# Graph attention over edge lists: scoring, maxima, weighing and finish of a batch run one iteration later

## The edit

Scores move from one iteration behind the indices to two, maxima, less_max, weigh and aggregate from two to three, and finish from three to four. The loops get one more iteration. eq gets three buffers, valid four, and the semaphores of the gathers three in turn. The transposes into OQ (turn) of batches from 3 on come after aggregate of batch k-3 on TensorE, and their copies (one_hots) after sums_out on ScalarE, because the OQ places are still in use until then. Blocks, tiles, operations, and the ring's size stay. The diff:

```diff
@@ -505,13 +505,13 @@
         wd = sbl("wd", [P, plan.word_room])
         wi = sbl("wi", [P, UK], I32)
         cand = sbl("cand", [P, UK * BITS], I32)
-        valid = sbl("valid", [P, 3, UK])
+        valid = sbl("valid", [P, 4, UK])
         mid = sbl("mid", [P, U])
         half_n = sbl("half_n", [P, U])
         part = sbl("part", [P, max(len(b) * b[0][4] for b in plan.batches)])
         place = sbl("place", [P, max(plan.size[k] * max(1, plan.steps(k)) for k in range(plan.nb))])
         slot_q = sbl("slot_q", [P, SIZE])
-        eq = sbl("eq", [P, 2, SK], BF16)
+        eq = sbl("eq", [P, 3, SK], BF16)
         sq = sbl("sq", [P, RING, H])
         jq = sbl("jq", [P, 5, SIZE])
         e = sbl("e", [P, RING, H])
@@ -559,7 +559,7 @@
         mid_ready, near_ready = sem("mid_ready"), sem("near_ready")
         none_ready, dnone_ready = sem("none_ready"), sem("dnone_ready")
         sel_read, sel_done, oqt_done, oq_ready, idx_ready = sem("sel_read"), sem("sel_done"), sem("oqt_done"), sem("oq_ready"), sem("idx_ready")
-        gathered = [sem(f"gathered{b}") for b in range(2)]
+        gathered = [sem(f"gathered{b}") for b in range(3)]
         e2_ready, rowe_done, max_ready, mback_done = sem("e2_ready"), sem("rowe_done"), sem("max_ready"), sem("mback_done")
         d_ready, p_ready, g_ready, agg_done = sem("d_ready"), sem("p_ready"), sem("g_ready"), sem("agg_done")
         ag_ready = sem("ag_ready")
@@ -571,10 +571,10 @@
         oq_n = [0]
         for k in range(NBT):
             oq_n.append(oq_n[-1] + -(-plan.size[k] // 8))
-        gat_need, tot = [], [0, 0]
+        gat_need, tot = [], [0, 0, 0]
         for k in range(NBT):
-            tot[k % 2] += 16 * plan.size[k]
-            gat_need.append(tot[k % 2])
+            tot[k % 3] += 16 * plan.size[k]
+            gat_need.append(tot[k % 3])
         NWH = sum(len(tile_rows(wh_table, t, t + 4)) for t in range(0, T, 4))
         POINTS = 4
         POOL_LN = T // 8 - 1
@@ -670,10 +670,10 @@
                 pool.wait_ge(summed, g)
 
             pool.wait_ge(wh_stored, 16 * NWH)
-            for k in range(NBT + 3):
-                tl = plan.tiles(k - 3)
+            for k in range(NBT + 4):
+                tl = plan.tiles(k - 4)
                 if tl:
-                    pool.wait_ge(var1_ready, 2 * (k - 3))
+                    pool.wait_ge(var1_ready, 2 * (k - 4))
                     g = slice(tl[0], tl[-1] + 1)
                     ch.step(nc.gpsimd.tensor_tensor(rstd[:, g], veps[:, g], half[:, g], ALU.pow))
                     nc.gpsimd.tensor_tensor(bias[:, g], bias[:, g], rstd[:, g], ALU.mult).then_inc(rstd1_ready, 1)
@@ -686,7 +686,7 @@
                         n = plan.block0[k] + b
                         pool.indirect_dma_start(G[:, plan.at[k] + b, :], None, wh_table,
                                                 bass.IndirectOffsetOnAxis(ap=idx[:, n:n + 1], axis=0)
-                                                ).then_inc(gathered[k % 2], 16)
+                                                ).then_inc(gathered[k % 3], 16)
 
         @block.scalar
         def _(act):
@@ -800,25 +800,25 @@
                     act.dma_start(rows, rows_h).then_inc(h1_stored, 16)
 
             sum_words_to(words_done(-1, POINTS - 1))
-            for k in range(NBT + 3):
-                elus(k - 3)
-                diagonals(k - 2)
+            for k in range(NBT + 4):
+                elus(k - 4)
+                diagonals(k - 3)
                 if k < NBT:
                     distances(k)
                 sum_words_to(words_done(k, 0))
-                exponentials(k - 2)
-                if k < NBT:
-                    one_hots(k)
+                exponentials(k - 3)
                 sum_words_to(words_done(k, 1))
                 if k == 1:
 
                     act.wait_ge(wh_stored, 16 * NWH)
                     act.wait_ge(mean_done, 1)
                     nc.scalar.copy(mwh[:, 0:D], ps[:, 7, 0:D]).then_inc(mean_ready, 1)
-                sums_out(k - 2)
+                sums_out(k - 3)
+                if k < NBT:
+                    one_hots(k)
                 sum_words_to(words_done(k, 2))
-                if k <= NBT:
-                    h1_out(k - 3)
+                if k <= NBT + 1:
+                    h1_out(k - 4)
                 sum_words_to(words_done(k, 3))
             h1_out(NBT - 2)
             h1_out(NBT - 1)
@@ -960,25 +960,28 @@
                     pe.wait_ge(dnone_ready, t + 1)
                     nc.tensor.matmul(ps[:, 6 + t % 2, 0:D + H], dnone[:, t - tl[0], :], mwh[:, :], start=False, stop=True).then_inc(agg_done, 1)
 
-            for k in range(NBT + 2):
+            for k in range(NBT + 3):
                 if k < NBT:
                     offsets(k)
-                max_back(k - 2)
+                max_back(k - 3)
                 if k < NBT:
                     select(k)
+                if k < 3:
                     turn(k)
                 if k == 0:
                     means()
                 pack_to(words_free(k, 0))
                 pack_to(words_free(k, 1))
-                if k == NBT:
-                    aggregate(k - 2, slice(0, 3))
-                    scores_by_row(k - 1)
-                    aggregate(k - 2, slice(3, None))
+                if k == NBT + 1:
+                    aggregate(k - 3, slice(0, 3))
+                    scores_by_row(k - 2)
+                    aggregate(k - 3, slice(3, None))
                 else:
-                    aggregate(k - 2)
-                    if 0 <= k - 1 < NBT:
-                        scores_by_row(k - 1)
+                    aggregate(k - 3)
+                    if 3 <= k < NBT:
+                        turn(k)
+                    if 0 <= k - 2 < NBT:
+                        scores_by_row(k - 2)
                 pack_to(words_free(k, 3))
 
         @block.vector
@@ -1106,7 +1109,7 @@
                         need(m)
                 yield
                 need(n)
-                vk = valid[:, k % 3, 0:nu * K].rearrange("p (u k) -> p u k", u=nu)
+                vk = valid[:, k % 4, 0:nu * K].rearrange("p (u k) -> p u k", u=nu)
                 yield from apart(V.tensor_scalar(vk, Xk[:, :, 0:K], float(C), None, ALU.is_ge))
                 mark(V.tensor_copy(Xk[:, :, K + 2], rown[:, :].broadcast_to([P, nu])))
                 if steps:
@@ -1143,7 +1146,7 @@
                 m = mark(V.tensor_scalar(half_n[:, 0:nu], Xk[:, :, K + 1], 0.5, None, ALU.mult))
                 if plan.free_after[k] >= 0:
 
-                    dve.wait_ge(agg_done, plan.tiles(plan.free_after[k])[-1] + 1)
+                    dve.wait_ge(mback_done, plan.free_after[k])
                 yield
                 need(n)
                 yield from apart(V.tensor_copy(Xh[0][:, :, 0:own], Xk[:, :, 0:own]))
@@ -1176,7 +1179,7 @@
                     n = mark(V.tensor_tensor(kq[:, ub], qpos[:, 0:unit[5]], meta[:, ub, 0], ALU.subtract))
                 yield
                 need(n)
-                eqk = eq[:, k % 2, 0:S * K].rearrange("p (b k) -> p b k", b=S)
+                eqk = eq[:, k % 3, 0:S * K].rearrange("p (b k) -> p b k", b=S)
                 pr = prod[:, 0:S * K].rearrange("p (b k) -> p b k", b=S)
                 slot = kq[:, bl]
                 if steps:
@@ -1206,10 +1209,10 @@
 
                 K, S = plan.batches[k][0][3], plan.size[k]
                 at = slice(plan.at[k], plan.at[k] + S)
-                dve.wait_ge(gathered[k % 2], gat_need[k])
+                dve.wait_ge(gathered[k % 3], gat_need[k])
                 yield from apart(V.tensor_tensor(e[:, at, :], sq[:, at, :], G[:, at, D:D + H], ALU.add))
                 yield from apart(V.scalar_tensor_tensor(out=e[:, at, :], in0=e[:, at, :], scalar=ALPHA, in1=e[:, at, :], op0=ALU.mult, op1=ALU.max))
-                eqk = eq[:, k % 2, 0:S * K].rearrange("p (b k o) -> p b k o", b=S, o=1).broadcast_to([P, S, K, H])
+                eqk = eq[:, k % 3, 0:S * K].rearrange("p (b k o) -> p b k o", b=S, o=1).broadcast_to([P, S, K, H])
                 ek = e[:, at, :].rearrange("p b (o h) -> p b o h", o=1).broadcast_to([P, S, K, H])
                 V.tensor_tensor(E2[:, 0:S * K * H].rearrange("p (b k h) -> p b k h", b=S, k=K), eqk, ek, ALU.mult
                                 ).then_inc(e2_ready, 1)
@@ -1223,7 +1226,7 @@
                     V.tensor_scalar(none[:, g], sums[:, g], C * (C - 1) / 2 * WORD, None, ALU.is_le).then_inc(none_ready, 1)
                 batch = plan.batches[k]
                 nu, K = len(batch), batch[0][3]
-                vk = valid[:, k % 3, 0:nu * K]
+                vk = valid[:, k % 4, 0:nu * K]
                 yield from apart(V.tensor_scalar(vk, vk, -1.0, BIG, ALU.add, ALU.mult))
                 dve.wait_ge(rowe_done, k + 1)
                 emk = em[:, 0:nu * K, :]
@@ -1321,29 +1324,29 @@
 
             take_words(-1, POINTS - 1)
 
-            for k in range(NBT + 3):
+            for k in range(NBT + 4):
                 new = k < NBT
```

(26 more changed lines are left out.)

## The computation

```python
def layer0(h, adj, W, a):                 # 4 heads of 32
    Wh = (h @ W).reshape(N, H, D)
    e = s_src[:, None, :] + s_dst[None, :, :]          # sums of Wh with halves of a
    e = jnp.where(e >= 0, e, ALPHA * e)
    e = jnp.where(adj[:, :, None] > 0, e, NEG_INF)
    attention = jax.nn.softmax(e, axis=1)
    return jax.nn.elu(jnp.einsum('ijh,jhd->ihd', attention, Wh).reshape(N, H * D))

x = x + layer0(relu(layernorm(x)), adj, W, a)
h = relu(layernorm(x))
x = x + max_over_neighbours(h, adj)       # 0 where a row has no neighbour
```

## Where the time went without the edit

| | |
|---|---|
| median of 3 runs | 521.98 us (517.84 to 525.8) |
| profiled execution, its span | 522.36 us, 520.7 us |
| busy PE, DVE, ACT, POOL | 357.9, 367.4, 224.5, 332.8 us |
| first gather of edge_max (L1398) starts | 326.68 us |

### Profiler output for the unedited kernel

How to read it: one execution, slowest core, us unless ns; L and a number is a source line. 1 busy time by engine, 2 the same in 40 slices (tenths; PEclk the granted TensorE clock), 3 DMA queues, 4 the chain that set the end, 5 groups by cost and what they waited for, 6 DMA issues and landing times. The chain is left out here.

```text
span 520.7 us, 9162 instructions
## 1 busy us (share of the span) xinstructions
PE 357.9 (69%) x2522; PEld 261.5 (50%) x2522; DVE 367.4 (71%) x1433; ACT 224.5 (43%) x721; POOL 332.8 (64%) x359
## 2 busy tenths in 40 slices
PE   0928675758898879895658552567766767677564
PEld 0824142535664747474648552345654555455443
DVE  6995985799697769798777765456565566565652
ACT  0652040321425253626245044456565566555651
POOL 6964435444767664777777602677777777777770
PEclk9967677889888888796858687587688787876985
DMA  7973999999999998822222101121222222222221
GB/s 278 424 292 126 400 422 361 401 359 400 354 386 396 418 371 351 308 55 55 60 54 78 40 31 50 42 56 52 61 57 65 65 61 72 66 75 70 71 73 33
DMA packets 27860, 96.20 MB, mean 185 GB/s; under 512 B 6624, under 2 KB 13152, under 8 KB 19616
## 3 DMA queue, kind: packets, MB, share of 16 engines
q1 hardware_dynamic: 15360, 71.51, 34.3%
q0 software_dynamic: 9344, 19.75, 14.9%
q10 hardware_dynamic: 3104, 4.33, 2.3%
HBM read 89.14 MB, written 6.42 MB: 184 GB/s over the span
## 5 line engine op out<-in xcount | busy, mean ns | idle before, releaser
L687 POOL DMA_INDIRECT G<-wh_table,idx x146 | 151.4, 1037 | 97.7 <-DVE idx L1203 55.0
L1398 POOL DMA_INDIRECT G<-h_table,idx x146 | 138.3, 948 | 49.1 <-issue 38.4
L1484 DVE TENSOR_TENSOR_SCAN S<-Fl,S,psf 128x128 f32<-128x128 f32 x107 | 51.3, 479 | 68.3 <-PE psf L1443 58.4
L1443 PE MATMUL psf<-identf,G 128*128 128x128 f32 x146 | 55.7, 381 | 56.8 <-DMA G<-h_table,idx 56.0
L840 PE MATMUL psf<-adjf,packw 128*128 128x512 f16 x256 | 75.5, 436 | 19.9 <-DMA adjf<-in_adj_dram 19.8
L1458 PE MATMUL psf<-Sb,OL 128*128 128x128 f32 x292 | 74.1, 347 | 0.0
L1422 ACT COPY Sb<-psf 128x128 f32<-128x128 f32 x146 | 38.8, 266 | 74.8 <-PE psf L1449 74.0
L1443 PEld LDWEIGHTS psf<-identf,G 128*128 128x128 f32 x146 | 24.0, 165 | 88.1 <-DMA G<-h_table,idx 85.6
L1408 ACT ACTIVATE dg<-identb,keep 128x128 bf16<-128x128 bf16 x146 | 58.9, 404 | 2.6 <-PEq L470 2.6
L1458 PEld LDWEIGHTS psf<-Sb,OL 128*128 128x128 f32 x292 | 59.4, 253 | 0.0
L957 PE MATMUL psf<-G,OQ 128*128 128x132 f32 x292 | 45.8, 310 | 12.9 <-DVE G L1265 12.9
(11 more groups left out here) (162 smaller groups left out, 644.0 us busy)
## 6 DMA issues: line engine op xcount, KB each, us to landing
adjf<-in_adj_dram SPq DMA_DIRECT2D x64, 1024.0 KB, 12.9
G<-wh_table,idx POOLq DMA_INDIRECT x146
G<-h_table,idx POOLq DMA_INDIRECT x146, 2.5
out_dram<-rows_out SPq DMA_DIRECT2D x32, 64.0 KB
wh_table<-OQ ACTq DMA_DIRECT2D x7, 272.0 KB, 7.9
h_table<-h1b ACTq DMA_DIRECT2D x3, 384.0 KB, 2.3
xsf<-in_x_dram SPq DMA_DIRECT2D x2, 512.0 KB, 9.5
xsf<-in_x_dram SPq DMA_DIRECT2D x2, 256.0 KB, 4.5
```

The source lines that it names most:

```text
L687: pool.indirect_dma_start(G[:, plan.at[k] + b, :], None, wh_table, bass.IndirectOffsetOnAxis(ap=idx[:, n:n + 1], axis=0)).then_inc(gathere ...
L1398: pool.indirect_dma_start(G1[:, n % NG, :], None, h1_table, bass.IndirectOffsetOnAxis(ap=idx[:, n:n + 1], axis=0)).then_inc(found[n % NG], 16)
L1443: nc.tensor.transpose(ps[:, 1 + m % 2, 0:P], G1[:, m % NG, :], ident[:, :]).then_inc(tr_done, 1)
L1484: V.tensor_tensor_scan(S[:, n % 5, :], Fl[:, n % 3, :], ps[:, 1 + n % 2, 0:P], start, ALU.mult, ALU.max).then_inc(scan_done, 1)
```

## Measured

Change in run time: +2.8%.

The changed kernel takes 536.8 us (median of 10 runs, 532.47 to 543.39) against 522.6 us of the kernel before (10 runs beside it), a ratio of 1.028 with a 95% interval of 1.023 to 1.033. It is 14.2 us slower. The profiled execution took 539.31 us, with a span of 537.7 us, 17.0 us more than the span before. It lies 2.5 us above the median of its kernel, so what its trace shows doesn't split the 14.2 us to the microsecond.

What follows compares the result with a forecast made beforehand. The adj load paces the loop until about 215 us, then VectorE's chain of short instructions, beside GpSimd's gathers of about equal time. Sum: 14.5 - 3.5 - 3 = 8 us more, predicted 530 us, range 521 to 539.

Steps and rivals of the forecast that it cites:

- the set of late stages and its iteration: Behind the load's end, where VectorE sets the end: one more batch's late stages and one more loop iteration, about 14.5 us.
- gather waits that go: VectorE's waits for gathers after 215 us disappear, since each gather gets one iteration more before its scores: about 3.5 us off.
- VectorE comes out of the loading stretch earlier: At the end of the adj load, VectorE, which lags behind it, comes out a little earlier: some 3 us off.
- the tail behind the last scores: From the last scores at 296.43 to 322.2 us: unchanged at 25.8 us.
- from the first part to the second: All of the 8 us falls before the second part starts, and the second part is unchanged.
- The load sets the pace until its end: Loop until about 215 us: the adj load paces, even with each iteration doing a smaller batch's later stages.
- strongest way to the other side: Loading stretch: VectorE paces, lighter iterations give back 1 or 2 us each, 8 and more in all; time stays 521 us.

## Looking back

### Why the prediction had the right direction and too small a size

The forecast was 530 us, 8 us more than before, and 536.8 us were measured, 14.2 us more: inside the range of 521 to 539, near its upper end. The chance of "slower by over 2%", which is what came, had been put at 0.35 and that of "within 2%" at 0.58.

The main cause: one more set of late stages (finish, maxima, less_max, weigh, scores of a batch) is left over when the load of adj ends, and from there on VectorE's chain sets the end, so the whole set is paid for. Shown by three kernels. With the order of before up to the end of the load and the delay put in only behind it, the kernel took 535.1 us against 520.7 (ratio 1.027), as slow as the change (1.028). With the delay kept until the load ended and then made up in one iteration, with no extra iteration and the old order behind it, it took 537.1 us against 522.6 (1.025), and the set that was made up took 16.9 us. With the delay made up while the load was still running, the stretch from the indices of batch 7 to the last instruction of VectorE in the first part was 96.1 us, as in the kernel before, where the change has 111.7; that kernel took 545.4 us all the same, because those indices came 19.5 us late: 13 us because the load had stood still, the rest between its end and the indices.

The forecast's sum beside what the profiled executions show:

| term | forecast, us | shown, us |
|---|---|---|
| the set of late stages and its iteration | 14.5 | 16.7 |
| gather waits that go | -3.5 | -3.6 |
| VectorE comes out of the loading stretch earlier | -3 | 0 |
| the tail behind the last scores | 0 | 2.5 |
| from the first part to the second | 0 | 1.5 |
| sum | 8 | 17.1 |

The 16.7 us are what is left of the growth from the indices of batch 7 to VectorE's last instruction (15.6 us) when the gather waits are put back and the tail is taken off. The medians differ by 14.2 us and not by 17. So the mechanism was right, no single term is off by more than 3 us, and four of the five errors point the same way.

Point by point:

- **The load sets the pace until its end (about 220 us), so lighter iterations there bring nothing: right.** VectorE was busy 111.7 us instead of 121.4 between 72 and 226 us, and the indices of batch 7 were ready at 225.9 us instead of 225.8. With that the forecast's strongest way to the other side, that VectorE paces this stretch and gains by lighter iterations, is refuted. The forecast nevertheless took off 3 us because VectorE would come out of the loading stretch earlier. Measured: 0. This term was wrong, and it is the largest of the errors: waits for the load filled what the lighter iterations left free.
- **The gather waits go away: right.** None is left after 226 us; before they made 3.6 us there. The indices of batch 9 came 8.4 us sooner behind those of batch 7 than before. Part of it are these waits, part the smaller batches in the late stages, and part TensorE's clock: the sums by row of the maxima took 4.18 us there, where the kernel before had 7.54 for as many matmuls in a stretch with a granted clock of 0.53 (TensorE, the kernel before, then the changed one):

```profile
255.58 7.54 PE L942 MATMUL psf<-E,OQ 128*128 128x64 f32 x36 [4.58 <-DVE E L1214]
```

```profile
252.07 4.18 PE L942 MATMUL psf<-E,OQ 128*128 128x64 f32 x36
```

- **One set and iteration more, priced at 14.5 us: too small by 2.2 us.** The price came from an iteration of before that took 17 us (17.3 from scores to scores), less something for a smaller batch. The same work, finish of batch 7, maxima and weigh of batch 8 and scores of batch 9, took 20.6 us in the changed kernel. In it VectorE waited 4.89 us for the sums of batch 7. The iteration ahead of it has no indices to build any more, so nothing covers the time in which TensorE sums that batch. In the kernel before this work comes right behind an iteration that still builds indices (3.4 us, from 275.48 to 278.86) between weigh and the sums, and VectorE didn't wait for those sums there. Two kernels that reordered this iteration showed no gain (ratios 1.026, interval 1.016 to 1.036, and 1.031, interval 1.025 to 1.037); only the second is sharp enough to speak against a gain of 3 us. So the wait seems to belong to the chain and not to its order.
- **The tail behind the last scores unchanged: not quite.** It took 27.5 us instead of 25.0. The first instruction of the maxima waited 4.75 us for TensorE instead of 2.88. In both kernels the sums of three tiles of batch 8 stand ahead of what it waits for; they took 5.4 us instead of 4.6, the third tile now at the lower clock level too (1.53 instead of 0.84 us for its six matmuls), and the scores came 0.8 us sooner behind weigh. The kernel before with nothing but the later transposes has the same longer tail, 27.5 us, so this growth doesn't need the extra iteration.
- **All is over with the last instruction of the first part: not quite.** From there to the first gather of the second part it took 6.2 us instead of 4.8. All kernels with the third gather semaphore and the third eq buffer show this 6.2, and the one without them doesn't; which of the two does it, or something that goes with them, wasn't tried.

A rival with a true core: the transposes that now wait for the sums of an older batch. Put into the kernel before on their own, they cost 0.7% by the ratio (interval 0.2 to 1.3), about 3.7 us, and 7.0 us by the medians of all executions (527.7 against 520.7), which would be half of the change's 14.2 us. How much of the change is theirs was not separated. Two things speak for a small share. The kernel that put the delay in behind the load and the one that made it up there do the transposes of batches 8 and 9 late for only one of the two each, where the change does both late, and cost as much. And in the two iterations where the change has them behind the load the sums by row start 1.2 and 0.7 us after the scores are written, which bounds how far the transposes can have held these sums up directly. It stays open.

### What to carry to other kernels

A deeper software pipeline doesn't lower an engine's work, it moves some of it to the end. Ask what paces each stretch: where a load does, taking work out of it brought nothing here, and the work that was left over behind it was paid for in full. Weigh that against the waits that the depth removes (here 4.4 us of gather waits over the whole loop against a set of some 17 us), and price the extra iteration with the waits that show when its neighbours have no other work to cover them.

### What the runs showed of the hardware

TensorE's clock after idle time adds to the exposed chain. Timeline of TensorE in the changed kernel, the sums of batch 7 that VectorE waits for:

```profile
286.75 1.69 PE L957 MATMUL psf<-G,OQ 128*128 128x132 f32 x6 [6.34 <-DVE G L1268]
...
293.44 0.84 PE L957 MATMUL psf<-G,OQ 128*128 128x132 f32 x6
...
294.34 0.84 PE L957 MATMUL psf<-G,OQ 128*128 128x132 f32 x6
...
295.24 4.13 PE L942 MATMUL psf<-E,OQ 128*128 128x64 f32 x36
```

Windows of two stretches in it (us; busy PE, PEld, DVE, ACT, POOL; granted clock, DMA share, GB/s):

```profile
286.75:288.20 1.45, 1.45 (x6) 1.45 (x7) 1.45 (x4) 0.00 (x0) 1.18 (x1) 0.50 0.20 48
293.40:295.20 1.80, 1.80 (x18) 1.80 (x18) 0.00 (x0) 0.54 (x2) 1.49 (x2) 1.00 0.36 87
```

The same six matmuls take 1.69 us after 6.34 us of idle time, at a granted clock of 0.50, and 0.84 us some 6 us later, at 1.00: the two levels, 1.2 and 2.4 GHz. From the first tile's start to that of the next work at 295.24 us it took 8.5 us; six tiles at the 0.90 us between the last two would be 5.4, so by this estimate the low level cost this chain about 3 us. The Trainium skill ("TensorE: Matmul & The Clock Gate", Part 1: The HAM clock gate) says that the default state is the throttled one and that activity releases the throttle. The trace agrees: each of the three times that TensorE had waited 5.0 to 6.3 us for weigh in these last iterations the first tile's six matmuls took 1.69 us. It isn't new with the change: the kernel before has the same 1.69 us after waits of 5.02 and 5.53 us, and after one of 2.33 us.

The load had no room for a pause. Before the change its DMA share is 0.96 from 72 to 226 us while VectorE is 79% busy (121.4 of 154 us), which looks like a loaded queue beside an engine with time to spare. Yet when a second set of late stages was put into one iteration there, it kept VectorE 16.5 us (9.3 of them busy, the rest mostly waits for TensorE), and the indices of batch 7 came 19.5 us late. The buffers hold three tiles of adj, and they didn't carry the load over the 25 us in which no words were taken: its DMA share fell to 0.13 from 197 to 212 us. The work that the change took out of this stretch gained nothing, and the same work put back in one piece cost more than its full length.
